# Scaling the feed-forward norm's result on ScalarE and adding the residual on GpSimd, with the weight transposes, the set-up of the next layer and the end of the feed-forward layer placed anew

### What does this kernel compute?

```python
# layer 0
x = x + _layernorm(_L0_attn_ref(_layernorm(x), W_qkv, b_qkv, W_vconv))
x = x + _layernorm(_L0_ffn_ref(_layernorm(x), W1, b1, W2, b2))        # the change acts here
# layer 1
x = x + _layernorm(_L1_attn_ref(_layernorm(x), basis, q_, k_, v_, o_coeffs, decay_logit, out_scale))
x = x + _layernorm(_L1_ffn_ref(_layernorm(x), ...))                    # gated attention, then 8 gated experts

def _L0_ffn_ref(x, W1, b1, W2, b2):        # FF = 4096
    h = gelu(einsum('bsd,fd->bsf', x, _ternary(W1)) + b1)
    return einsum('bsf,df->bsd', h, _ternary(W2)) + b2

def _L1_attn_ref(x, ...):
    q_w, k_w, v_w, o_w = (basis @ c.T for c in (q_coeffs, k_coeffs, v_coeffs, o_coeffs))
    # linear attention with decay, out = retrieved @ o_w.T * out_scale
```

### What does the change do?

The diff does the following.

- The residual sum: `x2_make` on VectorE (one operation on 128x1024) becomes `y_scale` on ScalarE and `y_add` on GpSimd. In the first stage of layer 1 they run for the last eight tiles.
- The weight transposes of a step move from between the outer matmuls to behind the third and fourth quarter of the inner ones, and VectorE makes both ternary blocks of a step at its start instead of between the adds.
- In the last chunk the token groups go in reversed order, and the statistics of the last group's tiles come behind all adds. In step 31 VectorE takes the statistics of layer 1's first four tiles.
- The set-up products of layer 1 go into the inner products of steps 29 to 31 (ten parts). The fence is gone.
- GpSimd issues the projection weights of five experts before the norm statistics of the last chunk, and of three after the last `y_add`.
- Several tiles change their place in SBUF (left out here), and the load of the residual follows the new order.

```diff
+    y_order = [i for g_ in (3, 2, 1, 0) for i in range(4 * g_, 4 * g_ + 4)]
+
+    def ffn_group(n):
+
+        return n % 4 if n < 28 else 31 - n
...
-    def fence(eng, k):
-        eng.drain().then_inc(s_fence, 1)
-        eng.wait_ge(s_fence, 4 * k)
...
+        def l1_setup(k):
+
+            if k == 0:
+                t.wait_ge(s_bl, 80)
+                t.wait_ge(s_wev, 64)
+            else:
+                t.wait_ge(s_sue, k)
+            if k < 2:
+                for c in range(ND):
+                    ins = t.transpose(ps_w[:, c * 128:(c + 1) * 128], basis_b[:, c * 256 + k * 128:c * 256 + (k + 1) * 128],
+                                      idbf[:])
+            elif k < 6:
+                lt, rt = (cf_b[:, 0:512], cf_b[:, 512:1024]) if k < 4 else (cf_b[:, 1536:2048], cf_b[:, 1024:1536])
+                for hk in range(2):
+                    ins = t.matmul(ps_wf[:, 0:256], lt[:, hk * 256 + (k % 2) * 128:hk * 256 + (k % 2 + 1) * 128],
+                                   rt[:, hk * 256:(hk + 1) * 256], start=(hk == 0), stop=(hk == 1))
+            else:
+                c, half = (k - 6) // 2, k % 2
+                for b in range(2):
+                    ins = t.matmul(ps_wf[:], BTm[:, b * 256 + c * 128:b * 256 + (c + 1) * 128],
+                                   basisT[:, b * 1024 + half * 512:b * 1024 + (half + 1) * 512],
+                                   start=(b == 0), stop=(b == 1))
+            ins.then_inc(s_su, 1)
...
         def ffn_inner(n):
-            c, g_ = n // 4, n % 4
-            if g_ == 0:
+            c, g_ = n // 4, ffn_group(n)
+            if n % 4 == 0:
                 t.wait_ge(s_wev, 8 * c + 4)
             if c == 0:
                 t.wait_ge(s_e2, 4 * g_ + 4)
...
                                    act_fm[:, dc * T + g_ * 512:dc * T + (g_ + 1) * 512],
                                    start=(dc == 0), stop=(dc == ND - 1))
                 ins.then_inc(s_h, 1)
+                if ic >= 2 and 1 <= n <= 28:
+                    wt_transposes(8 + 2 * (n - 1) + ic - 2)
+                if n >= 29 and 4 * (n - 29) + ic < 10:
+                    l1_setup(4 * (n - 29) + ic)
...
-                if u % 2 == 1 and n < 28:
-                    wt_transposes(8 + 2 * n + u // 2)
...
         ffn_inner(0)
         for n in range(1, 32):
             ffn_inner(n)
             ffn_outer(n - 1)
         ffn_outer(31)
-        fence(t, 1)
...
+        t.wait_ge(s_hev, 128)
+        t.wait_ge(s_sue, 10)
...
             if k == 0:
-                t.wait_ge(s_wq[0], 192)
-            if k == 4:
-                t.wait_ge(s_wq[1], 192)
+                t.wait_ge(s_wq[0], 240)
+            if k == 5:
+                t.wait_ge(s_wq[1], 144)
...
+            if p == 0:
+                t.wait_ge(s_yadd, 256)
...
-        def x2_make(i):
-            v.wait_ge(s_yr, i + 1)
-            v.wait_ge(s_xr[i % 2], 16 * (i // 2 + 1))
-            v.scalar_tensor_tensor(xrow(i), xrow(i), rY[:, i:i + 1], xr[i % 2][:],
-                                   ALU.mult, ALU.add).then_inc(s_x2y, 1)
+        def y_stats(x):
+            i = y_order[x]
+            half_stats(xrow(i), x % 2)
+            v.bn_aggr(mvY[:, 2 * i:2 * i + 2], bst[:, 12 * (x % 2):12 * (x % 2) + 12]).then_inc(s_yvar, 1)
+
+        def n3_stats(p):
+            half_stats(xrow(15 - p), p % 4)
+            v.bn_aggr(mvA[:, 2 * p:2 * p + 2], bst[:, 12 * (p % 4):12 * (p % 4) + 12]).then_inc(s_m3, 1)
+
+        def n3_evict(p):
+            v.wait_ge(s_t3, p + 1)
+            if p >= 2:
+                v.wait_ge(s_p, p - 1)
+            v.tensor_copy(n3t[p % 2][:], ps_t[p % 2][:]).then_inc(s_e3, 1)
 
         v.wait_ge(s_rows, 32)
         for n in range(32):
-            c, g_ = n // 4, n % 4
+            c, g_ = n // 4, ffn_group(n)
+            if n < 28:
+                ternary(8 + 2 * n)
+                ternary(9 + 2 * n)
+            if n == 31:
+                v.wait_ge(s_x2y, 4)
             for u in range(4):
                 i = g_ * 4 + u
-                o = i % 2
                 for half in range(2):
                     k = 8 * n + 2 * u + half
                     dd = X2[:, i * D + half * 512:i * D + (half + 1) * 512]
                     if c == 0:
                         v.tensor_add(dd, ps_y[k % 3][:], b2_bc[:, half * 512:(half + 1) * 512]).then_inc(s_yadd, 1)
                     else:
-                        v.wait_ge(s_yadd, k - 31)
+                        v.wait_ge(s_yadd, 8 * (4 * c - 4 + g_) + 2 * u + half + 1)
                         v.tensor_add(dd, dd, ps_y[k % 3][:]).then_inc(s_yadd, 1)
-                if u % 2 == 0 and n < 28:
-                    ternary(8 + 2 * n + u // 2)
-                if c == 7:
+                x = 4 * (n - 28) + u
+                if 28 <= n < 31:
                     v.wait_ge(s_yadd, 8 * n + 2 * u + 2)
-                    if i >= 2:
-                        v.wait_ge(s_x2y, i - 1)
-                    half_stats(xrow(i), o)
-                    v.bn_aggr(mvY[:, 2 * i:2 * i + 2], bst[:, 12 * o:12 * o + 12]).then_inc(s_yvar, 1)
-                    if i > 0:
-                        x2_make(i - 1)
-        x2_make(15)
-        fence(v, 1)
...
-            for u in range(4):
-                p = p0 + u
-                half_stats(xrow(15 - p), u)
-                v.bn_aggr(mvA[:, 2 * p:2 * p + 2], bst[:, 12 * u:12 * u + 12]).then_inc(s_m3, 1)
-            n3_evict(p0)
-            n3_evict(p0 + 1)
+            if s4 > 0:
+                v.wait_ge(s_x2y, 16)
+                for u in range(4):
+                    n3_stats(p0 + u)
+                n3_evict(p0)
+                n3_evict(p0 + 1)
...
+        def y_scale(x):
+            i = y_order[x]
+            s.wait_ge(s_yr, x + 1)
+            s.activation(xrow(i), xrow(i), AF.Identity, scale=rY[:, i:i + 1]).then_inc(s_ysc, 1)
+
+        def l1_setup_evict(k):
+            s.wait_ge(s_su, k + 1)
+            if k < 2:
+                ins = s.activation(basisT[:, k * 1024:(k + 1) * 1024], ps_w[:], AF.Identity)
+            elif k < 6:
+                ins = s.activation((Amat if k < 4 else BTm)[:, (k % 2) * 256:(k % 2 + 1) * 256], ps_wf[:, 0:256], AF.Identity)
+            else:
+                ins = s.activation(Zb[:, (k - 6) * 512:(k - 5) * 512], ps_wf[:], AF.Identity, scale=osc_pp[:, 0:1])
+            ins.then_inc(s_sue, 1)
...
         for n in range(32):
             c, g_ = n // 4, n % 4
             if n >= 2:
...
                 s.wait_ge(s_h, 4 * n + ic + 1)
                 s.activation(hf[n % 2][:, ic * 512:(ic + 1) * 512], ps_h[ic][:], AF.Gelu,
                              bias=b1_pp[:, c * 4 + ic:c * 4 + ic + 1]).then_inc(s_hev, 1)
-            if 1 <= n <= 28:
-                wt_evict(8 + 2 * (n - 1))
-                wt_evict(9 + 2 * (n - 1))
-        fence(s, 1)
-        s.wait_ge(s_su, 1)
-        for b in range(2):
-            s.activation(basisT[:, b * 1024:(b + 1) * 1024], ps_t[b][:], AF.Identity).then_inc(s_sue, 1)
-        for k in range(4):
-            s.wait_ge(s_su, k + 2)
-            dst = Amat if k < 2 else BTm
-            s.activation(dst[:, (k % 2) * 256:(k % 2 + 1) * 256], ps_pr if k < 2 else ps_q1,
-                         AF.Identity).then_inc(s_sue, 1)
-        for c in range(2):
-            s.wait_ge(s_su, c + 6)
-            s.activation(Zb[:, c * 1024:(c + 1) * 1024], ps_lo[:], AF.Identity, scale=osc_pp[:, 0:1]).then_inc(s_sue, 1)
-
+                if ic >= 2 and 1 <= n <= 28:
+                    wt_evict(8 + 2 * (n - 1) + ic - 2)
+                if n >= 29 and 4 * (n - 29) + ic < 10:
+                    l1_setup_evict(4 * (n - 29) + ic)
+                if n >= 30:
+                    y_scale(4 * (n - 30) + ic)
...
+            if s4 == 0:
+                for x in range(8, 12):
+                    y_scale(x)
             n3_apply(p0 + 2)
             p_evict(p0)
             n3_apply(p0 + 3)
             for u in range(1, 4):
                 p_evict(p0 + u)
+            if s4 == 0:
+                for x in range(12, 16):
...
-        for i in range(NT):
-            g.wait_ge(s_yvar, i + 1)
-            ch.link(g.tensor_scalar(pt4[:, 0:1], mvY[:, 2 * i + 1:2 * i + 2], EPS, 1.0, ALU.add, ALU.mult))
-            g.tensor_tensor(rY[:, i:i + 1], pt4[:, 0:1], mhalf[:, 0:1], ALU.pow).then_inc(s_yr, 1)
-            g.wait_ge(s_yr, i + 1)
-            ch.link(g.tensor_scalar(nmY[:, i:i + 1], mvY[:, 2 * i:2 * i + 1], rY[:, i:i + 1], -1.0,
-                                    ALU.mult, ALU.mult))
-        fence(g, 1)
-        for e in range(8):
+
+        def moa_weights(e):
             for x, nm in enumerate(("q_proj", "k_proj", "v_proj")):
                 g.dma_start(out=bass.AP(wqkv, e * 3072 + x * 128, [[24576, 128], [384, 8], [1, 128]]),
                             in_=inp["L1_ffn_" + nm][e * 1024:(e + 1) * 1024, :].rearrange("(c p) h -> p c h", p=128)
-                            ).then_inc(s_wq[e // 4], 16)
```

(114 more changed lines are left out.)

### What does the profiler show before the change?

The page is one execution under the profiler, slowest core; times in us unless marked ns, Lnnn a source line. Parts: engine busy times, 40 slices in busy tenths (PEclk is TensorE's granted clock), DMA queues, the critical chain, the costliest instruction groups (busy, mean ns, idle before and its releaser), DMA issues.

```text
span 2708.6 us, 33874 instructions; the slowest of 8 cores (2685.5 to 2708.6 us)
## 1 busy us (share of the span) xinstructions
PE 2151.9 (79%) x11650; PEld 1074.6 (40%) x11840; DVE 1136.2 (42%) x1888; ACT 742.1 (27%) x1091; POOL 309.1 (11%) x636
## 2 busy tenths in 40 slices
PE   3997896888888882356757756679999999999996
PEld 2443443333333331233434423344444444444442
DVE  4434854445444565335545445532121212222146
ACT  3554763222222210132131134441111111111122
POOL 4101422000000024311111000010000000000013
PEclk8998997999999996568878977789999999999998
DMA  7545754112112217500000040031111311212014
GB/s 156 100 100 167 245 192 125 55 63 63 55 55 63 70 55 106 73 1 32 9 24 32 16 78 1 1 63 32 32 32 32 63 32 32 46 27 53 32 61 157
DMA packets 98597, 177.92 MB, mean 66 GB/s; under 512 B 31728, under 2 KB 46080, under 8 KB 98432
## 3 DMA queue, kind: packets, MB, share of 16 engines
q0 software_dynamic: 64512, 66.68, 14.4%
q1 hardware_dynamic: 33920, 109.06, 12.4%
HBM read 199.88 MB, written 25.17 MB: 83 GB/s over the span
## 4 chain that ended last, share of the span: by engine, by line
PE 67%; DVE 14%; issue 8%; ACT 4%; POOL 4%; DMA 2%; DVEq 1%; POOLq 0%; ACTq 0%; SPq 0%
PE ps_m L917 15%; PE ps_h L536 8%; PE ps_i5a L899 8%; PE ps_i5b L899 8%; PE ps_qkv L403 6%; PE ps_pj L607 6%; PE ps_y L554 4%; DVE bst L938 4%; DVE wtb L1056 3%; PE ps_om L823 2%; PE ps_o L481 2%; DVE thr L1053 2%; PE ps_w L516 1%; PE ps_s L463 1%; ACT q_fm L1526 1%
## 5 line engine op out<-in xcount | busy, mean ns | idle before, releaser
L1290 DVE SCALAR_TENSOR_TENSOR X<-ps_m,rw_tm,X 128x512 f32<-128x512 f32 x256 | 191.1, 750 | 660.1 <-PE ps_m L917 660.1
L917 PE MATMUL ps_m<-w2b,hm 128*128 128x512 bf16 x2008 | 445.3, 379 | 4.0 <-DVE X L1290 1.9
L917 PEld LDWEIGHTS ps_m<-w2b,hm 128*128 128x128 bf16 x2048 | 200.3, 98 | 244.1 <-issue 3.3
L554 PE MATMUL ps_y<-w2c,hf 128*128 128x512 bf16 x1006 | 231.7, 382 | 20.2 <-DVE X L1082 19.0
L1082 DVE TENSOR_TENSOR X<-X,ps_y 128x512 f32<-128x512 f32 x224 | 148.1, 684 | 223.0 <-PE ps_y L554 223.0
L899 PE MATMUL ps_i5a<-q_fm,w1b 128*128 128x512 bf16 x1003 | 232.6, 382 | 8.9 <-ACT hm L1544 7.6
L899 PE MATMUL ps_i5b<-q_fm,w1b 128*128 128x512 bf16 x1003 | 230.0, 379 | 1.1
L536 PE MATMUL ps_h<-q_fm,w1c 128*128 128x512 bf16 x994 | 226.3, 384 | 1.7 <-issue 0.2
L1544 ACT ACTIVATE hm<-ps_i5a 128x1024 bf16<-128x1024 f32 x64 | 65.5, 1023 | 537.7 <-PE ps_i5a L899 537.7
L607 PE MATMUL ps_pj<-wqkv,n1b 128*128 128x384 bf16 x1024 | 195.7, 345 | 4.9 <-DVE acc L1106 4.9
L403 PE MATMUL ps_qkv<-n_fm,wbuf 128*128 128x512 bf16 x747 | 177.7, 391 | 11.7 <-DVE n_fm L955 6.7
(11 more groups left out here) (303 smaller groups left out, 2328.9 us busy)
## 6 DMA issues: line engine op xcount, KB each, us to landing
wabs<-L_ffn_W SPq DMA_DIRECT2D x64, 512.0 KB, 5.9
tw<-L_ffn_W SPq DMA_DIRECT2D x64, 512.0 KB, 3.7
w1b<-L_ffn_w POOLq DMA_DIRECT2D x8, 2048.0 KB, 13.8
w2b<-L_ffn_w POOLq DMA_DIRECT2D x8, 2048.0 KB, 13.3
xs<-L_attn_x SPq DMA_DIRECT2D x8, 1024.0 KB, 8.4
xin<-L_attn_x POOLq DMA_DIRECT2D x16, 512.0 KB, 8.4
x_sc<-xin POOLq DMA_DIRECT2D x16, 512.0 KB, 5.9
xr<-x_sc SPq DMA_DIRECT2D x16, 512.0 KB, 3.3
```

Of the source, the lines that this page charges most:

```text
L554: ins = t.matmul(ps_y[k % 3][:], hf[n % 2][:, ic * 512 + u * 128:ic * 512 + (u + 1) * 128], w2c[c % 2][:, ic * 1024 + half * 512:ic * 1024 ...
L917: ins = t.matmul(ps_m5[k % 4][:], hm[n % 2][:, ic * 512 + u * 128:ic * 512 + (u + 1) * 128], w2b[:, o + ic * 1024 + half * 512:o + ic * 10 ...
L1290: v.scalar_tensor_tensor(dd, ps_m5[k % 4][:], rw2_tm[:, i * 8 + e:i * 8 + e + 1], dd, ALU.mult, ALU.add).then_inc(s_mev, 1)
```

### How fast was the old version?

| what | value |
|---|---|
| measured, median of 3 | 2712.03 us (2707.67 to 2716.97) |
| profiled execution: its own time, span of its slowest core | 2710.48 us, 2708.6 us |
| spans of the eight cores | 2685.5 to 2708.6 us |
| busy: PE, DVE, ACT, POOL | 2151.9, 1136.2, 742.1, 309.1 us |
| idle of PE before the weight transposes (L516), released by VectorE's `wtb` | 95.7 us |
| window 502 to 936 us (feed-forward steps): PE, DVE, ACT busy, granted clock | 358.9 of 434 us, 217.0, 115.2, 1.00 |
| window 966 to 1039 us (last steps): PE, DVE busy, granted clock | 53.6 of 73 us, 55.7, 0.91 |
| window 1060 to 1150 us (behind the fence): PE busy, granted clock | 28.2 of 90 us, 0.54 |
| window 2000 to 2700 us (the experts' matmuls): PE busy, granted clock | 679.5 of 700 us, 0.99 |

### What happened to the run time?

Faster: a run takes 4.6% less time than it did.

The kernel after takes 0.9539 of the time before (95% interval 0.9496 to 0.9583): 125 us less on 2712.03 us, that is some 2587 us. Its undisturbed executions took 2589.57 and 2584.97 us; two others fell in a slower state of the chip (2712.28 and 2892.91 us) and are left out of the ratio. In the profiled execution the slowest core, core 6, has a span of 2588.0 us (core 0 had 2708.6 us before).

The account below looks back on a forecast made before the run. The prediction took TensorE to set the pace in the feed-forward steps, with VectorE stopping it twice in each. Gains of 84 and 52 us less 10 us made 126 us, hence 2586 us, range 2556 to 2624 us.

Parts of the forecast that it names:

- 84 us for the steps: Feed-forward steps: hiding the ternary work behind the inner product cuts 18.2 to 15.2 us, 3.0 us times 28 steps.
- 52 us for the last steps and the stop: Behind the last outer product: nearly all of a 57 us gap goes, about 10 stay; VectorE's lighter last steps give 5.
- what comes back: Layer 1's first stage: eight GpSimd adds (22 us), nine issues and eight ScalarE scalings cost 10 us net of overlap.
- the sum of 15.0 us: One feed-forward step: inner and outer matmuls about 6.9 us each, plus two weight transposes of 0.61 us each.
- net of what overlaps: Layer 1's first stage: adds, issues and scalings were charged only 10 us, the rest taken to overlap with other work.
- The way to the other side: GpSimd's adds hold layer 1's first stages over 100 us, transposes still wait: near 2725 us; slower given 0.02.
- the prediction's third step: Layer 1's first stage: a GpSimd add takes 2.7 us, with a reciprocal chain of 2 us beside it per tile.

### Why was the prediction right, and where its terms were off?

The forecast was 2586 us with a range of 2556 to 2624 us; the kernel takes some 2587 us. The mechanism was right, but that the sum came out to 1 us is luck, for its terms were off both ways. The prediction had 84 us for the steps and 52 us for the last steps and the stop, and took off 10 us for what comes back. The traces of the slowest cores show 95 + 61 - 24 us, and the mean of the eight cores 95 + 57 - 24 us, of which some 5 us are lost again by a later start and behind the first projection.

**The main cause: the ternary work is taken out of TensorE's way.** The prediction said that TensorE sets the pace of the feed-forward steps but waits twice in each for a ternary block (weights turned into three values) that VectorE makes between its adds, and that a step falls from 18.2 to 15.2 us. That is the mechanism. With this part alone, on the kernel before, the time falls to 0.9647 (0.9630 to 0.9664), by 96 us; with this part alone taken back, on the kernel after, it rises by 94 us and both waits of 1.51 us are back. Of the 125 us it carries three quarters. The term was 84 us, some 12 us too small: a step fell to 14.7 us, not 15.2. The 0.61 us of a group of transposes was taken from its row, but the next matmuls start 0.45 us behind its start, and the 0.2 us between the sum of 15.0 us and the expected 15.2 us isn't there. TensorE is busy in 399.0 of 399 us in these steps, so no wait is left in them. The granted clock stays at 1.00 in them, before and after: the fuller stream cost no clock. The page "Trainium Kernel Development and Optimization" of the Trainium skill (section Performance Expectations) warns that busy time of matmuls is a bad measure of distance to the roofline, because they are pipelined. This trace agrees that matmul rows overlap (0.45 us from start to start, 0.61 us in the row), so the step has to be read from start to start.

**The last steps and the stop behind the last outer product.** The prediction said that nearly all of the stop's 57 us go, 10 stay, and the last steps give 5 more: 52 us. The traces have 57.6 us before and 7.8 us after, and 11 us from the last steps: 61 us. In the last steps it had the cause, VectorE's lighter work, whose waits fall from 19.0 to 9.8 us. It left out that TensorE's granted clock, 0.91 there before, would be 1.00 after, and that the set-up products cost 3.5 us. For the stop it named several causes together (rest of the norm, fence, set-up, issues). With only the 24 weight DMAs issued late again the stop is 46.96 us and the kernel 28 us slower. So it was mostly the issues: GpSimd issues fifteen, stands 21.66 us before the sixteenth, issues the others, and only then computes the deviation that layer 1's first norm waits for. The fence, the set-up and the rest of the norm together were the smaller part, some 10 us.

**What comes back.** The prediction charged 10 us for the eight adds, nine issues and eight scalings in layer 1's first stage; the traces show 24 us (96.9 us before from the first transposes to the first projection, 121.1 us after). The size of an add was near: estimated at 2.7 us, measured at 2.35 us. What failed is the step "net of what overlaps". GpSimd works in order, and the reciprocal of the first output norm stands behind the whole block of 30.5 us (967.0 to 997.5 us), of which the adds, with their waits for the residual, take 22.5 us. VectorE had its statistics 10 us after the start of that block and waited 21.27 us, against 1.15 us before the change: this is 20 of the 24 us. The other 4 us come earlier. The first output statistics stand 34.7 us behind the first transposes, against 31.0 us before, and ScalarE's first four scalings (4.25 us) stand between the normalised tiles that TensorE transposes there. It isn't the clock: the granted clock is 0.54 in this stage before and 0.53 after. With the eight adds and their scalings on VectorE as one operation each, the first stage is 13.6 us shorter and the kernel takes 0.9483 (0.9462 to 0.9503) instead of 0.9539 (0.9496 to 0.9583); with the nine issues out of it, it is 7.6 us shorter.

**The part that names the change is no gain by itself.** With all 16 residual sums as one VectorE operation each, the kernel takes 0.9502 (0.9485 to 0.9519) against 0.9539; the intervals overlap, so the runs do not show it slower than the form with ScalarE and GpSimd. By the traces the split is worth 7 us in the last steps (9 us on the other seven cores), where VectorE is what TensorE waits for, and costs 13 us in the first stage, where VectorE is idle. The mixed form, GpSimd for the first eight and VectorE for the others, has the lowest ratio of all, 0.9483, though its interval overlaps with that of 0.9502.

**The way to the other side** (adds several times slower than estimated, and transposes that still wait inside the inner product, for some 2725 us) did not come: an add took 2.35 us, and in the timelines after VectorE has made a step's two ternary blocks 3.1 and 5.5 us into the inner product, and their transposes stand 5.2 and 7.4 us into it.

### What carries over to other kernels?

Where a fast engine waits for a short piece of work that another one makes between other duties, make that piece one phase earlier, when the fast engine has a long block to run; some 3.5 us were lost here in each of 28 steps, 3.0 us of it in two waits of 1.5 us. Look at what stands behind a block of DMA issues on a compute engine: it is in order, and an issue that has to wait holds the arithmetic that others wait for. Moving an operation to a slower engine paid here only where the faster one was the limit at that very moment; the same move won 7 us in one stage and lost 13 us in the next. And when two traces are set against each other, take events that stand at the same place in both programs: from the first outer product to the last weight transposes it is 102 us less after (498.8 and 396.6 us), but 7 us of that is an outer product that the new order puts behind them.

### What did the runs show of the hardware that was not expected?

A tiny operation of GpSimd (128x1) took six times as long (1.14 us against 0.19 us) when it started beside VectorE's residual operation. Timelines of the kernel before, VectorE first:

```profile
1032.17 1.28 DVE L1065 SCALAR_TENSOR_TENSOR X<-X,rsY,xr 128x1024 f32<-128x1024 f32 x1
...
1032.37 1.14 POOL L1643 TENSOR_SCALAR pt<-mvY 128x1 f32<-128x1 f32 x1 [1.94 <-DVE mvY L1090]
```

It ends at 1033.51 us, just behind VectorE's operation (1033.45 us). Its mean is 1016 ns in the kernel before. In the kernel after, where VectorE has no such operation, it is 190 ns. With all residual sums back on VectorE it is 697 ns, for only some of these operations start beside one:

```profile
L1685 POOL TENSOR_SCALAR pt<-mvY 128x1 f32<-128x1 f32 x16 | 11.2, 697 | 30.1 <-DVE mvY L1069 29.6 <-POOL nmY L1688 0.4
```

VectorE's adds out of PSUM have no such effect: several of GpSimd's 190 ns operations lie inside them (one at 901.90 us in the kernel after, inside two adds from 901.70 to 902.98 us). The Trainium skill, page "SBUF — State Buffer", section "SBUF: two separate sides", states that a VectorE operation with two inputs in SBUF and a GpSimd operation that reads SBUF take one shared pair of ports as an exclusive lock, and that the later one blocks; these rows agree. It means that the reciprocal of the prediction's third step, counted at 2 us from rows of before, takes only 1.3 us once VectorE's operation is gone (885.76 to 887.09 us).

The second is the stop in a run of DMA issues on GpSimd: fifteen go out in 13 us, and the sixteenth waits 19.62 us (before) or 21.66 us (issued late in the kernel after). With fifteen and, some 105 us later, nine, there is none. What fills up there (the transfers are 256 KB each) no run here tells.
